# Batch 0's attention: GpSimd's mixing of batch 1's streams behind rows three to seven of a group instead of four to eight

**Trace summary.** One profiled execution on the slowest core, in us unless ns is written; L12 is line 12 of the kernel. 1 busy time (PEld: TensorE's weight loads), 2 busy tenths in 40 slices (PEclk: granted clock), 3 DMA queues, 4 the chain that ended last, 5 costly groups with the idle time before them and its releaser, 6 DMA issues. The chain is left out here.

```text
span 2413.3 us, 34772 instructions
## 1 busy us (share of the span) xinstructions
PE 2244.0 (93%) x11194; PEld 1817.2 (75%) x11194; DVE 1545.9 (64%) x3821; ACT 1085.7 (45%) x2327; POOL 1016.4 (42%) x1126
## 2 busy tenths in 40 slices
PE   5588897999999999999998896999999999999998
PEld 4454476888888888878777674888888888888886
DVE  4588654777677777766655464657575656666665
ACT  3356433545454544444444231545454545444444
POOL 2543511636354444585845010616252534434341
PEclk9899998999999999999999997999999999999999
DMA  9500356010101010102010464010101010101010
GB/s 348 193 1 10 134 211 222 26 46 25 61 9 61 9 61 11 59 20 66 20 50 6 169 247 144 19 53 17 52 26 54 15 61 9 61 9 61 23 35 31
DMA packets 74020, 164.97 MB, mean 68 GB/s; under 512 B 4704, under 2 KB 38880, under 8 KB 67296
## 3 DMA queue, kind: packets, MB, share of 16 engines
q1 hardware_dynamic: 73504, 162.69, 19.2%
q10 hardware_dynamic: 432, 1.32, 0.2%
HBM read 113.14 MB, written 72.61 MB: 77 GB/s over the span
## 5 line engine op out<-in xcount | busy, mean ns | idle before, releaser
L1632 DVE TENSOR_TENSOR pT<-psum,pT 128x512 fp32r<-128x512 f32 x576 | 386.9, 688 | 258.7 <-ACT pT L1680 256.4
L1532 POOL TENSOR_TENSOR probs_even<-probs_even,rinv 128x1024 f32<-128x1024 f32 (+2 forms) x192 | 240.9, 1255 | 575.6 <-DVE rinv L1623 575.6
L1680 ACT ACTIVATE pT<-psum 128x512 fp32r<-128x512 f32 x576 | 329.2, 596 | 308.8 <-PE psum L1741 308.5
L1618 DVE CUSTOM_DVE_ANT_0 psum<-psum,causal 128x256 f32<-128x256 f32 (+7 forms) x512 | 385.7, 767 | 39.5 <-PE psum L96 35.4
L1671 ACT ACTIVATE probs_even<-psum,nmax 128x1024 f32<-128x1024 f32 (+3 forms) x256 | 204.5, 799 | 252.4 <-DVE nmax L1618 249.0
L1532 POOL TENSOR_TENSOR probs_odd<-probs_odd,rinv 128x896 f32<-128x896 f32 (+2 forms) x192 | 199.4, 1046 | 251.7 <-DVE rinv L1623 251.7
L94 PE MATMUL psum<-keys,q 128*128 128x512 f32 (+3 forms) x768 | 266.3, 347 | 6.8 <-DMA keys<-k_parts 3.1
L96 PE MATMUL psum<-keys,q 128*128 128x512 f32 (+3 forms) x768 | 262.5, 342 | 0.0
L95 PE MATMUL psum<-keys,q 128*128 128x512 f32 (+3 forms) x768 | 262.4, 342 | 0.0
L94 PE MATMUL psum<-pT,vals 128*128 128x512 f32 x576 | 256.3, 445 | 4.1 <-DVE pT L1632 0.2
L1671 ACT ACTIVATE probs_odd<-psum,nmax 128x896 f32<-128x896 f32 (+3 forms) x256 | 176.7, 691 | 148.3 <-DVE nmax L1618 145.6
(11 more groups left out here) (291 smaller groups left out, 4464.2 us busy)
## 6 DMA issues: line engine op xcount, KB each, us to landing
k_parts<-kv_out SPq DMA_DIRECT2D x32, 512.0 KB, 4.5
wq<-wq_copy SPq DMA_DIRECT2D x16, 1024.0 KB, 4.8
wo<-wo_copy SPq DMA_DIRECT2D x16, 1024.0 KB, 4.8
v_parts<-kv_out SPq DMA_DIRECT2D x32, 512.0 KB, 4.0
keys<-k_parts SPq DMA_DIRECT2D x32, 512.0 KB, 4.7
vals<-v_parts SPq DMA_DIRECT2D x64, 256.0 KB, 3.2
acc<-in_x SPq DMA_DIRECT2D x4, 1024.0 KB, 12.2
xn_later<-xn SPq DMA_DIRECT2D x1, 2048.0 KB, 14.3
```

What stands on the lines that cost most here:

```text
L1532: pool.tensor_tensor(p, p, rinv[:, u, h:h + 1].to_broadcast([P, (TB - u) * P]), ALU.mult).then_inc(p_ok, 1)
L1618: dve.tensor_tensor_reduce(out=row, in0=row, in1=causal[:, S - n:S], scale=-1.0, scalar=-2 * MASKED, op0=ALU.add, op1=ALU.min, accum_out=n ...
L1632: dve.tensor_tensor(pT[:, n % PT_SLOTS, 1, :], bank[T_BANK + n % 2], f32(pT[:, n % PT_SLOTS, 0, :]), ALU.subtract).then_inc(t_lo, 1)
L1680: act.activation(pT[:, n % PT_SLOTS, 0, :], bank[T_BANK + n % 2], ACT.Copy).then_inc(t_hi, 1)
```

**Old kernel.**

| what | value |
|---|---|
| median of 3 runs | 2416.65 us (2415.68 to 2420.78) |
| profiled execution, its span | 2415.36 us, 2413.3 us |
| busy PE / DVE / ACT / POOL | 93% / 64% / 45% / 42% |
| group 5 (from 1000 us to 1115 us): PE idle for POOL, for keys | 3.5 us, 1.1 us |
| group 6 (1115 to 1230): PE idle for POOL, for keys | 3.8 us, 2.0 us |
| group 7 (1230 to 1345): PE idle for POOL's probs_even | 1.3 us |
| PE idle for POOL or keys in four stretches of groups 0 to 4, from 445 us to 900 us | none listed |

**Task.**

```python
# layer 0, of one token: 4 streams of 128 channels
x_mixed = einsum('btij,btjc->btic', H_res, x_streams)      # j = 4 streams
y_distributed = einsum('btc,btn->btnc', y, H_post)
x = x + attention0 + (x_mixed + y_distributed).reshape(B, T, nC)
# layer 1, 8 groups of 4 heads
scores = where(causal, q @ k.T * scale, -1e9)
attn = softmax(scores); out = (attn @ v) @ Wo.T
```

**Change tried.**

`u` is the row's index from 0. The number of steps in a row stays 3; what a group doesn't get done within five rows is drained at its end, as before. The last group has 10 steps: before they fill rows u = 3 to 5 and one step of u = 6, after rows 2 to 4 and one step of u = 5. The 15 steps of the other two fill five rows.

```diff
                         pool.tensor_tensor(p, p, rinv[:, u, h:h + 1].to_broadcast([P, (TB - u) * P]), ALU.mult).then_inc(p_ok, 1)
-                        if mixes_later and it >= mixing_from and u >= 3 and h:
+                        if mixes_later and it >= mixing_from and 2 <= u <= 6 and h:
                             for _ in range(h):
                                 next(beside, None)
```

**Estimate beforehand.** TensorE was taken to bound batch 0's attention, waiting for GpSimd where it mixes. Terms: -16.6 us of old costs, +8.4 us of new stalls, +1 us of clock, giving -7.2 us, 2409.5 us; range 2404 to 2417.5 us.

**Effect.** About level: a run takes 0.29% less time than it did.

The kernel takes 2409.7 us (median of 7 runs, 2405.13 to 2411.31) against 2416.65 us; the ratio is 0.9971 with a 95% interval of 0.9959 to 0.9983, so 4 to 10 us faster. The profiled execution spans 2408.5 us against 2413.3 us. The stretches where the change acts are therefore compared one by one.

What follows compares the result with a forecast made beforehand.

Steps and rivals of the forecast that it cites:

- What the old waits cost: Groups 5 and 6: last-row waits, late keys and slower clock cost 15.3 us before the change, all of it to go.
- Why the last row is free: Last row: two 2.4 us steps fewer ahead of its last division, so no wait there and keys in time.
- The new stall at the fourth row: Groups 5 and 6, u = 3: of 7 us added, gaps absorb some 4.5 us and 2.6 us arrive as a stall.
- The second stall, at the fifth row: Groups 5 and 6: the second tile's load (2.9 us) falls ahead of row 4's division, adding a 1.6 us stall.
- The clock, the term that was mis-sized: TensorE's clock behind the new stalls: 1 us allowed in all, as short stalls may not lower it.
- The sum: Whole kernel: 16.6 us gained, 8.4 us of stalls and 1 us of clock back, net -7.2 us, 2409.5 us.
- Group 7: Group 7: its loss of 1.3 us goes, and it gets no stalls back because it splits no wq.
- The way to the other side: Groups 5 and 6: four stalls each lower the clock 2.4 us, last row held 2 us: +5.4 us, 2422 us; slower 0.06.

**Why the prediction was right, and which steps and terms in it were off.**

**The cause.** The change is 7 us faster (2416.65 to 2409.7 us), because the mixing that GpSimd does beside batch 0's attention (five steps a tile, each placed behind a division whose row TensorE waits for) now begins one row earlier, in the third row, where GpSimd had idle gaps of 2.95 us and, up to the fourth row's second division, of 1.01 and 1.10 us. The third tile's mixing of group 5 ends 5.8 us earlier in the group, so the next group's keys, whose load stands behind it, come in time, and the long waits of 3.5 and 3.8 us at the last row give way to shorter ones at the fourth and fifth. In the profiled runs the two groups with three tiles are 6.0 us shorter (242.8 to 236.7 us). By the rows that is 1.0 us less waiting for GpSimd (7.3 to 6.3 us), 3.1 us of waits for keys, and 2.3 us of TensorE's busy time (230.9 to 228.6 us) with the same instructions at a better clock, 6.4 us, less 0.4 us of small waits. The group with two tiles is 1.8 us shorter. The waiting for GpSimd itself is the smallest of the three parts. The shares come from one execution of each kernel; the time at the slower clock varies between executions.

**What the old waits cost.** I said that the waits of the last row, the keys behind it and the slower clock cost 15.3 us in the two groups, and that all would go. With the mixing left out each group lasts 113.2 us, so the two had 16.4 us to lose; none of the old waits is in the trace after. Right, 1 us too small; the part that was too small is the clock, put at 4.9 us. TensorE is busy 230.9 us in the two groups before, and 225.0 us with the same mixing in a kernel whose clock stays at 1.00 there (one step of each group moved from the last row to the third, and the third tile's load moved behind the keys'): 5.9 us.

**Why the last row is free.** I said that two steps fewer would stand ahead of its last division. That count was wrong: 13 of the 15 steps stood ahead of it before, all 15 do now, and counted from the fourth row on it is 12 for 13. In group 5 the division starts 1.2 us later in the group than before (103.8 for 102.6 us), in group 6 0.3 us later. TensorE doesn't wait for it because it comes there later still, having waited at the fourth and fifth rows and run at the slower clock behind: its transposes of the last row start 1.5 and 0.6 us later in their groups than before. Up to that point nothing is gained. The stretch behind it, where the clock stays high and the keys are there, is 3.6 and 4.5 us shorter. So the outcome named, no wait at the last row, was right, and the reason given for it wasn't.

**The new stall at the fourth row (u = 3, called row 3 in the prediction).** I said that the division ended 0.05 us ahead of the transposes, so that what the gaps don't absorb of 7 us arrives as 2.6 us of waiting. Measured 2.66 us in group 5 and 2.52 us in group 6. With one step kept in the third row instead of three, this wait was absent. Right, and its cause is shown.

**The second stall, at the fifth row.** I put it at 1.6 us; it was 0.65 and 0.41 us. The division of group 5 came 6.0 us later in the group than before, where I had said 5.4 us, but TensorE was itself 1.8 us later than the first wait made it, by the slower clock behind that wait. A delay that both sides share isn't a wait.

**The clock, the term that was mis-sized.** I allowed 1 us in all, as short waits might not lower the clock. Both waits of 2.5 to 2.7 us did: ten microseconds at 0.83 each time. TensorE is busy 228.6 us in the two groups, against 224.5 us without mixing. Of these 4.1 us, 0.6 us is there with the mixing even at full clock (225.0 us), and 3.5 us is the slower clock. The Trainium skill, page "TensorE: Matmul & The Clock Gate", section "Wait — 56ns, not 53.3ns?", states 426.7 ns from start to start for 512 columns at 1.2 GHz; the trace agrees with 0.43 us. Its 215.7 ns at 2.4 GHz is a little under the 0.23 us measured here.

**The sum.** What comes back was to be 8.4 us of waits and 1 us of clock, 9.4 us; the two groups stand 10.3 us above the floor of no mixing, from 6.3 us of waits, 3.5 us of clock and 0.6 us of busy time that comes with the mixing. The waits were put too high, the clock too low, and the old cost too low as well. These errors nearly cancel, so that 2409.5 us is so close to 2409.7 us is in part luck.

**Group 7** was to gain the 1.3 us that TensorE waited for GpSimd at the seventh row's transposes. It gained 1.8 us, but not there: 1.17 us of idle time is left at that place after the change, and 1.16 us with no mixing at all. The two idle times ahead of it fell from 1.58 and 1.81 us to 1.10 and 1.19 us. Nor is the size firm: the same stretch takes 113.9 us with no mixing and 113.1 us in the fastest kernel with it. This term's total was luck.

**The way to the other side** took four slower clocks and a last row still held up. Two waits were followed by a slower clock, the other two were only 0.65 and 0.41 us long, and the last row's wait was gone. How near the other side lies is shown by the 15 steps put behind the fourth to seventh rows alone: the last row was free there too, but the kernel took 2419.12 us (ratio 1.0023, 1.0012 to 1.0035), with 14.4 us of waits for GpSimd in the two groups of a profiled run that was longer than that median by 7 us.

**What stood behind it.** Against the kernel before, it was enough to move a single step of each group's 15, from between the last row's divisions to behind the third row's second division: TensorE never waited for GpSimd in the two groups. It then waited 5.9 us for keys, and the time was 2407.13 us, which isn't clear of the change's 2409.7 us. The keys' load stood in SyncE's order behind a load that waited for the mixing. With that load moved behind the keys' as well, the kernel took 2399.07 us, 0.9938 of the kernel before; with no mixing at all it is 0.9943 (2399.75 us), the same within the intervals. Moving the load alone, with the mixing where it was, took the two groups from 242.8 to 237.5 us, though the total, 2412.56 against 2415.44 us, isn't clear of the spread.

**What to carry to other kernels.**

When side work on a second engine is moved earlier, write down, for each point where the bottleneck engine waits for it, when the result is ready and when it is wanted: a full engine moves its lateness to the first point without slack, and what counts is how much of the moved work falls into real idle gaps. Moving all three steps of the row overfilled the gaps; moving one fitted. Look also at what else waits for the side work's end in an in-order queue, here a load of keys behind a load of streams. That was worth 3.1 us before the change, and 5.9 us once the first wait had been taken away.

**What the runs showed of the hardware.**

Of ten waits of 2.5 us or more on TensorE in groups 5 and 6 of these traces, nine were followed by a stretch at a lower granted clock. Behind the wait of 2.66 us after the change the matmuls came at the slower pace, 0.43 us apart, for some 2 us once the transposes were done, behind that of 3.51 us before it for some 5 us. It isn't a matter of the wait's length alone. Of two waits of 2.11 and 2.09 us with the steps behind the fourth to seventh rows, the first was followed by matmuls 0.43 us apart and the second wasn't. With one step in the third row the two waits for keys were 2.98 and 2.89 us, and only the second was followed by a lower clock. These are the stretches with each wait's end or what follows it:

```profile
1090.00:1100.00 10.00, 7.02 (x32) 5.49 (x31) 3.51 (x7) 3.01 (x5) 1.90 (x1) 1.00 0.61 205
1210.00:1220.00 10.00, 9.88 (x36) 8.00 (x37) 3.36 (x7) 3.01 (x5) 2.91 (x2) 0.83 0.26 105
```

A multiplication and an addition of 128x512 float32 on GpSimd took 1.05 and 1.29 us. The Trainium skill, page "GPSIMD Engine Reference", section "3.1 Elementwise — side-by-side cycle accounting", gives about 2.6 cycles for an element with two inputs; by that an estimate for 512 elements at its 1.2 GHz is 1.11 us, between the two. The added 34.6 us of GpSimd's work beside it lengthened VectorE's busy time in group 5 by 0.8 us (76.5 to 77.3 us) and the group by 0.3 us.
